# Interleaved slots, halved key loads, a fold in pairs, and another order of tiles in a decoder layer

### What does this kernel compute?

```python
x = x + attn(layernorm(x), Wq, Wk, Wv, Wo, pek, pev)    # causal, 16 heads of 16, relative keys and values
#   scores = (q.k + q.pek[clip(k - q, -256, 256) + 256]) / 4; out = (softmax @ v + softmax @ pev[...]) @ Wo.T
x = x + xattn(layernorm(x), ctx, Wq, Wk, Wv, Wo, bo)    # 16 heads of 64 over 77 context rows
x = x + ffn(layernorm(x), wg, W, b)                     # top-1 of 8 experts, 256 tokens each at most
```

### What does the change do?

Slot n of `q6`, `k6` and `p6` now lies on partitions n, n + 6, n + 12 and so on, in place of 16 neighbours. The order of tiles starts with tile 0, whose 128 keys are loaded by themselves (part 4); the other keys of the first batch follow in two halves, with the first tiles' bias between them, and the stores of the later parts behind them. In the front the relative scores of the first tile move ahead by two to three projections, the first half of the values is projected between queries and keys, and the third term of each split moves from VectorE to GpSimd; the value table `pvt` and the second padding now follow that work on GpSimd's queue. The fold issues units in pairs, one head of rows 0 to 63 and one of rows 64 to 127 in turn, into two banks, and the pairs of u use four banks. `copy_h`, `take_rest` and `take_values` are parts of the old loops by themselves.

```diff
-SLOT_RUNS = ((0, 3), (3, 5), (5, 6))
-STACK = len(Q_SLOTS) * HD
+SLOTS = len(Q_SLOTS)
+STACK = SLOTS * HD
...
-STEPS = ((0, 7), (0, 0), (0, 6), (0, 1), (0, 5), (0, 2), (0, 4), (0, 3),
-         (1, 3), (1, 2), (1, 4), (1, 1), (1, 5), (1, 6), (1, 7), (1, 0))
+STEPS = ((0, 0), (0, 7), (0, 1), (0, 6), (0, 2), (0, 5), (0, 4), (0, 3),
+         (1, 3), (1, 2), (1, 4), (1, 1), (1, 5), (1, 7), (1, 6), (1, 0))
 LAST = len(STEPS) - 1
...
-        KEY_PARTS = ((0, SEQ, 0), (SEQ + P, SEQ + BANK, BANK + P), (SEQ + BANK, 2 * SEQ, 0), (SEQ, SEQ + P, BANK))
-        SECOND_KEYS = {(0, 5, 3): (1, 0, 2), (0, 2, 0): (1, 2, 4), (0, 2, 1): (1, 4, 6), (0, 4, 3): (3, 0, 6),
+        KEY_PARTS = ((P, SEQ, P), (SEQ + P, SEQ + BANK, BANK + P), (SEQ + BANK, 2 * SEQ, 0), (SEQ, SEQ + P, BANK), (0, P, 0))
+        SECOND_KEYS = {(0, 5, 3): (1, 0, 2), (0, 4, 0): (1, 2, 4), (0, 4, 1): (1, 4, 6), (0, 4, 3): (3, 0, 6),
                        (0, 3, 3): (2, 0, 2), (1, 3, 0): (2, 2, 4), (1, 3, 1): (2, 4, 6)}
...
+
+        def unit_bank(n):
+
+            if XKV <= n < XU:
+                return (S_BANK + 2, T_BANK)[(n - XKV) // 2 % 2] + n % 2
+            return S_BANK + 2 + n % 2
...
-        REL_AT = {(2, 2): (0, 1), (2, 3): (2, 3), (3, 0): (4, 5), (3, 1): (6, 7)}
+        REL_AT = {(1, 3): (0, 1), (2, 0): (2, 3), (2, 2): (4, 5), (2, 3): (6, 7)}
 
         def load_q(eng, st):
 
             b, i = STEPS[st]
             for n, term in enumerate(Q_SLOTS):
                 src = qparts.ap()[term].rearrange("(h d) n -> d h n", d=HD)
-                eng.dma_start(q6[n * HD:(n + 1) * HD, st % 3, :, :], src[:, :, b * SEQ + i * P:b * SEQ + (i + 1) * P]
+                eng.dma_start(q6[n:STACK:SLOTS, st % 3, :, :], src[:, :, b * SEQ + i * P:b * SEQ + (i + 1) * P]
                               ).then_inc(s_q0[st] if st < 3 else s_q[st % 3], 16)
...
-                eng.dma_start(k6[n * HD:(n + 1) * HD, :, at:at + k1 - k0], src[:, :, k0:k1]).then_inc(s_k[part], 16)
+                eng.dma_start(k6[n:STACK:SLOTS, :, at:at + k1 - k0], src[:, :, k0:k1]).then_inc(s_q0[0] if part == 4 else s_k[part], 16)
...
             for u in range(2):
                 store_parts(u)
             sp.wait_ge(s_pkd, 16)
-            for n0, n1 in SLOT_RUNS:
-                sp.dma_start(p6[n0 * HD:n1 * HD, :], pparts.ap()[0:n1 - n0].rearrange("t d j -> (t d) j")).then_inc(s_p6, 16)
-            for u in range(2, 8):
+            for n, term in enumerate(K_SLOTS):
+                sp.dma_start(p6[n:STACK:SLOTS, :], pparts.ap()[term]).then_inc(s_p6, 16)
+            for u in (2, 3):
                 store_parts(u)
-            for u in (0, 1, 4, 5):
+            for u in range(4):
                 sp.wait_ge(s_parts[u], 16)
             load_q(sp, 0)
-            store_parts(8)
-            for u in (2, 3, 6, 7):
+            load_k(sp, 4)
+            for u in range(4, 8):
+                store_parts(u)
+            write_rel(0, 0)
+            write_rel(0, 1)
+            for u in range(4, 8):
                 sp.wait_ge(s_parts[u], 16)
-            load_k(sp, 0)
-            store_parts(9)
-            load_q(sp, 1)
-            store_parts(10)
-            write_rel(0, 0)
-            store_parts(11)
-            write_rel(0, 1)
-            store_parts(12)
+            load_k(sp, 0, 0, 2)
             write_rel(0, 2)
             sp.wait_ge(s_pad[0], 32)
             read_bias(0, 0)
-            store_parts(13)
             write_rel(0, 3)
             for c in range(1, QUADS):
                 read_bias(0, c)
+            load_q(sp, 1)
+            load_k(sp, 0, 2, 6)
+            for u in range(8, 16):
+                store_parts(u)
             load_q(sp, 2)
-            for u in range(14, 16):
-                store_parts(u)
             sp.wait_ge(s_pad[1], 16)
             for st in range(1, LAST + 1):
                 for c in range(QUADS):
...
-            sp.wait_ge(s_rv, 4 * LAST + 4)
+            sp.wait_ge(s_rv, 4 * LAST + 8)
...
+            def lowest(u):
+
+                pool.wait_ge(s_mid, u + 1)
+                nc.gpsimd.tensor_tensor(parts[:, u % PARTS, 2, :], rest[:, u % 2, :], parts[:, u % PARTS, 1, :], ALU.subtract
+                                        ).then_inc(s_lo, 1)
+
             deviation(0)
             pool.wait_ge(s_set, 2)
             pad_half(0)
             pool.dma_start(rel.ap()[0:1, P - 1:P], border[0:1, 1, 0:1]).then_inc(s_pad[0], 16)
-            deviation(1)
+            for g in range(GROUPS):
+                if g + 1 < GROUPS:
+                    deviation(g + 1)
+                for u in range(4 * g, 4 * g + 4):
+                    lowest(u)
             pool.wait_ge(s_pvd, 32)
             for blk in range(PV_BLOCKS):
 
                 pool.dma_start(pvt[:, blk, :], bass.AP(tensor=pvrows, offset=blk * P * HD, ap=[[HD, P], [1, P * HD]])
                                ).then_inc(s_pvt, 16)
-            deviation(2)
             pad_half(1)
-            deviation(3)
 
...
+                dve.wait_ge(s_hi, u + 1)
+                if u >= 2:
+
+                    dve.wait_ge(s_lo, u - 1)
+                nc.vector.tensor_tensor(rest[:, u % 2, :], full[:, u % 2, :], parts[:, u % PARTS, 0, :], ALU.subtract
+                                        ).then_inc(s_rest, 1)
...
+                take_rest(4 * g + 1)
+                if g == 0:
+                    dve.wait_ge(s_pkp, 1)
+                    nc.vector.tensor_tensor(pk_r[:, :], pk_d[:, :], pk_parts[:, 0, :], ALU.subtract
+                                            ).then_inc(s_pkp, 1)
+                take_rest(4 * g + 2)
+                take_values(g, 0)
+                if g == 0:
+                    dve.wait_ge(s_pkp, 3)
+                    nc.vector.tensor_tensor(pk_parts[:, 2, :], pk_r[:, :], pk_parts[:, 1, :], ALU.subtract
+                                            ).then_inc(s_pkp, 1)
+                take_rest(4 * g + 3)
+                if g + 1 < GROUPS:
+                    copy_h(g + 1)
...
-                if g in (1, 3):
-                    copy_unit(XKV + 4 + g)
+                copy_unit(XKV + 5 + 2 * g)
             add_folded(LAST)
-            copy_unit(XKV + 9)
+            copy_unit(XKV + 13)
             finish(LAST)
-            for n in range(XKV + 11, XU, 2):
-                copy_unit(n)
+            copy_unit(XKV + 15)
...
             def rel_scores(st, pair):
 
                 if pair == 0:
-                    pe.wait_ge(s_q0[st] if st < 3 else s_q[st % 3], 16 * len(Q_SLOTS) * max(1, st // 3))
+                    loads = len(Q_SLOTS) + len(K_SLOTS) if st == 0 else len(Q_SLOTS) * max(1, st // 3)
+                    pe.wait_ge(s_q0[st] if st < 3 else s_q[st % 3], 16 * loads)
...
+                        mm = pe.matmul(ps[:, unit_bank(n), at:at + CK], context_weights(what[0], kc, m), context(kc),
+                                       start=(kc == 0), stop=(kc == 1))
+                mm.then_inc(s_xw, 1)
+
+            def fold_pair(n):
+
                 if n == XKV:
 
                     pe.wait_ge(s_xo, 16)
-                    for k in range(2):
-                        pe.wait_ge(s_xwc[k], XKV // 2)
                 if n == XU:
                     pe.wait_ge(s_xq, 16)
...
+                free = XKV if n < XKV + 4 else n - 2 if n < XU else n
+                for k in range(2):
+                    pe.wait_ge(s_xwc[k], free // 2)
+                for at in range(len(units[n][2])):
+                    for n_ in (n, n + 1):
+                        what, part, hs = units[n_]
+                        h, bank = hs[at], unit_bank(n_)
                         rows = slice(XD * (h % 2), XD * (h % 2) + XD)
-                        mm = pe.matmul(ps[:, bank, at * CK:(at + 1) * CK],
-                                       xq_w[rows, h // 2, kc * P:(kc + 1) * P], xkT[rows, h // 2, :],
-                                       start=True, stop=True)
-                else:
-                    _, b_, hs = what
-                    for at, h in enumerate(hs):
-                        rows = slice(XD * (h % 2), XD * (h % 2) + XD)
-                        mm = pe.matmul(ps[0:NCTX, bank, at * D:(at + 1) * D],
-                                       xvT[rows, h // 2, b_ * NCTX:(b_ + 1) * NCTX], xo_w[rows, h // 2, :],
-                                       start=True, stop=True)
-                mm.then_inc(s_xw, 1)
+                        if what == "g":
+                            mm = pe.matmul(ps[:, bank, at * CK:(at + 1) * CK],
+                                           xq_w[rows, h // 2, part * P:(part + 1) * P], xkT[rows, h // 2, :],
+                                           start=True, stop=True)
+                        else:
+                            mm = pe.matmul(ps[0:NCTX, bank, at * D:(at + 1) * D],
+                                           xvT[rows, h // 2, part * NCTX:(part + 1) * NCTX], xo_w[rows, h // 2, :],
+                                           start=True, stop=True)
```

(185 more changed lines are left out.)

### What does the profiler show before the change?

One profiled execution on the slowest core, in us unless ns is written; L12 is line 12 of the kernel. 1 busy time (PEld: TensorE's weight loads), 2 busy tenths in 40 slices (PEclk: granted clock), 3 DMA queues, 4 the chain that ended last, 5 costly groups with the idle time before them and its releaser, 6 DMA issues.

```text
span 850.3 us, 20072 instructions
## 1 busy us (share of the span) xinstructions
PE 717.5 (84%) x7718; PEld 519.4 (61%) x7718; DVE 566.9 (67%) x1537; ACT 475.4 (56%) x1283; POOL 219.0 (26%) x317
## 2 busy tenths in 40 slices
PE   4870798798997999888989999989969999999744
PEld 2540466476665666665667676775846777777534
DVE  4750596786775788767688888734655677777533
ACT  2650587686675767766677776633225555555311
POOL 2100013114024444544321312100330021122235
PEclk9995799999999999999999999999989999999968
DMA  7889844747469668995594462484326011000061
GB/s 249 291 160 167 282 108 127 222 148 216 151 197 232 195 198 253 204 312 160 161 277 154 141 199 64 109 253 155 92 109 238 13 38 38 24 32 34 30 233 41
DMA packets 111469, 134.06 MB, mean 158 GB/s; under 512 B 12732, under 2 KB 100957, under 8 KB 110736
## 3 DMA queue, kind: packets, MB, share of 16 engines
q1 hardware_dynamic: 104400, 114.41, 45.8%
q0 software_dynamic: 6976, 18.39, 8.0%
HBM read 78.11 MB, written 57.14 MB: 159 GB/s over the span
## 4 chain that ended last, share of the span: by engine, by line
PE 60%; DVE 7%; DMA 7%; ACT 6%; issue 5%; POOL 2%; SPq 0%; POOLq 0%; DVEq 0%; ACTq 0%
PE ps L1559 10%; PE ps L1758 8%; PE ps L1721 8%; PE ps L1580 8%; PE ps L1597 6%; PE ps L1548 4%; DMA bias<-rel 4%; ACT prob L903 3%; PE ps L1449 2%; PE ps L1737 2%; PE ps L1610 2%; PE ps L1695 2%; DMA xin<-slots 2%; DVE far L1122 1%; DMA rel<-rel_out 1%
## 5 line engine op out<-in xcount | busy, mean ns | idle before, releaser
L903 ACT ACTIVATE prob<-ps,low 128x1024 f32<-128x1024 f32 (+7 forms) x256 | 190.9, 756 | 24.7 <-DVE low L1126 24.2
L1559 PE MATMUL ps<-idf,prob 128*128 128x128 f32 x1152 | 176.1, 281 | 6.6 <-DVE pT L1138 3.7
L1559 PEld LDWEIGHTS ps<-idf,prob 128*128 128x128 f32 x1152 | 130.3, 143 | 34.6 <-issue 19.1
L917 ACT COPY bandT<-ps 128x384 f32<-128x384 f32 (+3 forms) x192 | 91.8, 478 | 99.1 <-PE ps L1559 97.8
L1548 PE MATMUL ps<-k,q 96*128 96x512 bf16 (+3 forms) x384 | 105.3, 332 | 19.8 <-ACT prob L903 17.5
L729 POOL TENSOR_SCALAR_AFFINE_SELECT bandT<-bandT 128x512 f32<-128x512 f32 x48 | 30.5, 636 | 342.9 <-PE ps L1580 342.9
L1126 DVE CUSTOM_DVE_ANT_0 ps<-ps,bias,far 128x384 f32<-128x384 f32 x160 | 100.1, 626 | 5.7
L1122 DVE TENSOR_REDUCE far<-ps 128x1 f32<-128x640 f32 (+4 forms) x160 | 88.3, 552 | 21.8 <-PE ps L1548 13.6
L987 ACT ACTIVATE xp<-ps,xlow 128x77 f32<-128x77 f32 x256 | 78.8, 362 | 32.6 <-DVE xlow L1267 32.6
L1138 DVE COPY pT<-ps 128x512 f32<-128x512 f32 (+3 forms) x132 | 72.3, 547 | 35.2 <-PE ps L1559 34.2
L855 ACT COPY rel_out<-ps 128x512 f32<-128x512 f32 (+1 forms) x128 | 71.9, 565 | 31.1 <-DMA rel<-rel_out 26.5
(11 more groups left out here) (160 smaller groups left out, 1073.9 us busy)
## 6 DMA issues: line engine op xcount, KB each, us to landing
bias<-rel SPq DMA_DIRECT2D x48, 768.0 KB, 6.0
rel<-rel_out SPq DMA_DIRECT2D x56, 512.0 KB, 4.2
q<-qparts POOLq DMA_DIRECT2D x78, 64.0 KB, 4.5
slots<-blank SPq DMA_DIRECT2D x1, 4112.0 KB, 14.1
rel<-border POOLq DMA_DIRECT2D x2, 2048.0 KB, 9.3
bias<-rel SPq DMA_DIRECT2D x8, 512.0 KB, 5.0
qparts<-parts SPq DMA_DIRECT2D x8, 384.0 KB, 4.0
kparts<-parts SPq DMA_DIRECT2D x8, 384.0 KB, 5.8
```

The source lines that it names most:

```text
L903: nc.scalar.activation(probs_of(n, 0, (i + 1) * P), score(n), ACT.Exp, bias=low[:, h % 4:h % 4 + 1], scale=-1.0).then_inc(s_exp, 1)
L917: ins = nc.scalar.copy(to, ps[:, T_BANK + bank, (a - k0) * P:(z - k0) * P].rearrange("p (k n) -> p k n", n=P))
L1559: mm = pe.transpose(ps[:, T_BANK + bank, (kb - k0) * P:(kb - k0 + 1) * P], probs_of(n, kb * P, (kb + 1) * P), idf[:, :])
```

### How long did it take before?

| | before |
|---|---|
| median of 3 runs | 852.1 us (851.19 to 853.49) |
| profiled execution | 852.16 us, its span 850.3 us |
| TensorE matmul (PE) busy | 717.5 us, 84% of the span |
| VectorE (DVE) busy | 566.9 us, 67% |
| ScalarE (ACT) busy | 475.4 us, 56% |
| GpSimd (POOL) busy | 219.0 us, 26% |
| DMA | 134.06 MB, 158 GB/s on the mean |
| mean granted TensorE clock | 0.959 of full speed |

### What was predicted before the run?

The prediction took the front, where the change acts first, to be bound by transfers. From 852 us it subtracted 20 us for the front and 10 us for the fold, giving 822 us, range 800 to 842.

### Did it help?

New time over old: 0.9744, so faster.

| | before | after |
|---|---|---|
| median | 852.8 us (851.19 to 854.0) | 831.34 us (828.81 to 832.06) |
| ratio to before | | 0.9744, 95% interval 0.9716 to 0.9772 |
| profiled span | 850.3 us | 830.1 us |
| DMA | 134.06 MB, 158 GB/s | 134.07 MB, 162 GB/s |
| mean granted TensorE clock | 0.959 | 0.946 |

What follows compares the result with a forecast made beforehand.

Steps and rivals of the forecast that it cites:

- the right mechanism: Front, key loads: slots spread over every sixth partition move near 300 GB/s, so 3 MB of keys take 10 us, not some 27.
- The step that failed: Front: the second tile starts about when the first started before, 90 to 100 us, small tile already behind it; gain 20 us.
- the small tile out of the way: Front: the small tile, which took about 19 us before, runs while the large keys land.
- The fold: At the fold: row halves working side by side save part of some 28 us of units; 10 us with the exposed copies.
- The way to the other side: Front: strided partitions bring no speed, 11 MB deferred transfers hold the second tile until about 125 us; 860 us; slower 0.05.

### Why was the prediction right, and where its sum was not?

**The main cause is where the slots lie.** Each slot of the stacked queries and keys was loaded into 16 neighbouring partitions; the change spreads it over every sixth. Made alone in the old kernel, this measured 833.26 us beside 853.85, a ratio of 0.9742, as much as the whole change (831.34 us, 0.9744). Taken out of the changed kernel alone, it left 845.94 us. I had forecast that the keys would go at the rate of other transfers, near 300 GB/s, and land in 10 us in place of 27. That was the right mechanism, sized too high: with spread slots alone the last of the six key loads landed after 14.4 us, 27.0 before, and ScalarE's wait for the write of relative scores behind them fell from 23.8 to 8.2 us. While neighbouring slots loaded, the DMA engines moved 114 to 129 GB/s at full occupancy; while the spread ones did, 218 to 246 GB/s, other transfers among them. The Trainium skill's page "SBUF — State Buffer", section "Door 1: The DMA port swizzle", gives 16 SBUF ports chosen by bits of the partition number, and about 109 GB/s for partitions 0 to 15, which reach four of them; the trace agrees with its 114 to 129 GB/s. By that page's formula partitions 0, 6, ... 90 reach 13 ports, an estimate, since the page has no such stride.

**A term was missing.** I priced the spread slots in the front only. They paid again later. The second batch's keys arrive during self-attention, and in the old kernel two reads of bias, of 12.10 and 13.12 us, stood on the chain beside those loads. From the third tile to the fold the old kernel took 411.3 us; with spread slots it took 405.8 and, in a second kernel that is the same up to the fold, 402.9, so that 3 us are spread between executions. The whole change took 402.5; with neighbouring slots put back in it, it was 407.9, and a bias read of 13.61 us was on the chain again. So the spread slots gave some 5 to 8 us there. That the bias reads carry it is read from the chains. The queries of each tile landed sooner too, after 3.6 us on the median in the whole change and 4.5 before, and no run tells the two apart.

**The step that failed: that the second tile would start where the first had started.** I forecast that attention would begin near 62 us with the one-block tile, and that the eight-block tile, which had started at 99.62 us, would start between 90 and 100 us with the small tile behind it, a gain of 20 us. The small tile started at 76.24 us, the eight-block tile at 109.41 us, 9.8 us later than before. Having the small tile out of the way was worth 14.5 us, not the 19 that I had counted: the eight-block tile led to the third in 39.0 us in place of 53.5. So the lead at the third tile was 14.5 - 9.8 = 4.7 us. Two things held the eight-block tile:

- The first tile's scores were moved ahead in the projections, and TensorE stood there 9.5 us for that tile's queries and keys, which SyncE issued from 35.53 to 43.3 us as twelve small loads of 0.61 us each. With the scores put back to their old place the small tile started at 65.41 us and the kernel took 826.97 us.
- Even so the eight-block tile started at 103.94 us. Its relative scores are computed and written beside the small tile, and that write stood behind key loads and part stores in SyncE's one queue: ScalarE waited 24.3 us for it. I had named these transfers as what must pass, but given them no more time than the old kernel's key loads took. Whether the queue's order or the mere bytes set the delay stays open: part stores put ahead of the writes made the start later, 109.61 us, and 4 MB moved out of this stretch brought the two tiles' starts from 33.2 to 22.2 us apart, but delayed the first by 9 us.

The old order with the same spread slots starts the eight-block tile at 87.53 us and reaches the third tile at 141.60 us; the new one reaches it at 148.40. The small tile is hidden in the new order, but the large one starts 22 us later. Spread slots and the fold in pairs in the old order measured 825.42 us: the new order takes back about 6 us. Most of that is the early scores, since with these put back the new order reached the third tile at 142.94 us, and its 826.97 us are not clear of noise from the 825.42. Without spread slots the new order showed no gain up to the fold, which that kernel began at 565.48 us, the old one at 564.39.

**The fold was sized about right.** A unit is a group of small matmuls that use one half of the array's rows. I put 10 us for units issued in pairs, one of each half. The fold up to cross-attention took 8.6 us less in the change, and the pairs added to the spread slots 7.8 us between medians. The reason was partly other than put. In the old kernel eight matmul records of two units, one in each half of the rows, took 1.03 us, and four of one unit 1.01 us: units that stood next to each other already ran side by side. So the sixteen value units held the old chain for about 11 us, where I had counted 1.01 us for each; in the change they hold it for 8.2. The pairs put every unit next to its partner, and with four banks the copies hardly stand between the value units any more, one piece of 0.70 us on the chain in place of four of 0.60. No run separates the pairs from the banks. The Trainium skill's page "TensorEngine Tiling (Array Packing)", section "When to Use Tiling", gives two row tiles for a contraction of 64; the 1.03 against 1.01 us agree.

**The forecast sum** was 20 + 10 = 30 us against 21.5 measured. By the runs it is about 21 for the spread slots (front and later tiles together), 8 for the fold, less 6 to 8 for the new order. That the total fell inside the range is in part luck: the missing term and the failed one partly cancel. The way to the other side that I named, spread partitions without speed, did not come; the changed kernel with neighbouring slots, which shows its price, started the eight-block tile at 118.58 us and measured 845.94 us, where I had put 125 and 860.

### What carries over to other kernels?

Where a transfer into few partitions keeps the DMA engines fully occupied at a third of the rate of its neighbours, look at which partitions it fills before moving it in the queue: an interleaved layout of the stack cost three more small loads here and brought as much as the whole change. Beginning with the smallest tile moves the wait to the second tile if that tile's inputs go through the same queue in program order; read when the second tile can start, not the first. Work moved ahead must have its inputs there: count the time to issue them, 0.61 us for each of twelve small loads here. And price a faster load at each place where the same load happens.

### What did the runs show of the hardware that was not expected?

- Issuing a store on SyncE took 7.48 us in one instance in the changed kernel and held the chain for 14.75 us in one instance with neighbouring slots (line 571), where the median issue of such a store was 0.75 to 0.92 us. The queue's engine stood, and everything behind it in program order with it, while the DMA share stood at 0.95 to 1.04 (70 to 90 us in the changed kernel).
- 4 MB issued early from GpSimd's queue stretched a store of 384 KB on SyncE's queue from 3.27 to 12.74 us, and with it TensorE's wait for the keys behind that store from 9.5 to 18.9 us; two queues did not keep them apart.
